# The last group of a two-layer gated transformer kernel taken in two halves, with the dispatch weights spread by TensorE

## What was changed

Three parts. (1) In the last group, everything from the merge to the store (merge, out1, norm, gate, up4, down4, out) is done per half h of two batch elements (256 tokens), the first half beginning after mix 1 among the probs and mix of elements 2 and 3. (2) In that group the dispatch weights no longer go through DRAM: they are split in two float32r parts, turned by TensorE, and per expert pair one float32r matmul with a 32 x 128 selector writes the spread weights to a PSUM bank (bc), from which b_bc multiplies. The selector is put into wq_hi by GpSimd. Groups 0 to 2 keep the DRAM way. (3) In the order of pieces for all groups, k1 and the first value block(s) of the next group's layer 1 ("e") move in among down4 of the group before; some pieces (c3T, c3s, gather, norms, q) change place, and so do some banks.

```diff
-        STEP_B_BANKS = [("k1", 5), (("xT", 1), 6), (("v1", 0), 7), ("q1", 5), (("v1", 1), 6), (("v1", 2), 7), (("v1", 3), 7)]
+        STEP_B_BANKS = [("k1", 5), (("v1", 0), 6), (("xT", 1), 6), (("v1", 1), 7), ("q1", 5), (("v1", 2), 7), (("v1", 3), 7)]
...
+            if b == 0:
+                use("c3T", 0)
             for i in range(2):
                 use(("av", b, i), 2 + i)
             use(("den", b), 4)
-            if b == 0:
-                use("c3T", 4)
...
-        for name, bk in [("mix", 7), ("mix_n", 5), ("mix_t", 6), ("o1", 5), (("xT", 2), 7), ("lgT", 5), ("lg", 5)]:
-            tail_use(name, bk)
-        for i, name in enumerate(up4_order):
-            tail_use(name, [6, 7, 5][i % 3])
-        tail_use("down4", 7)
+            if b % 2:
+                tail_use(("mix", b // 2), 7)
+        for h, banks in enumerate([[4, 4, 4, 4, 4, 4, 4], [5, 6, 5, 7, 6, 6, 6]]):
+            for name, bk in zip(["mix_n", "mix_t", "o1", ("xT", 2), "lgT", "lg", "dT"], banks):
+                tail_use((name, h), bk)
+            for i in range(EB + 2 * SB):
+                tail_use((TAIL_UP4[i], h), [0, 1, 2][i % 3])
+            for i in range(EB):
+                tail_use((("bc", i), h), [4, 3][i % 2])
+        for h in range(2):
+            tail_use(("down4", h), [5, 7][h])
...
         def head_steps():
-            yield from [("b_turn3",), ("b_k1",), ("b_kmask",), ("a_q", 2), ("b_q1",), ("a_q", 3), ("b_v1", 0), ("b_vd", 0), ("a_xb",), ("n_load",)]
+            yield from [("b_turn3",), ("b_kmask",), ("a_q", 2), ("b_q1",), ("b_v1", 1), ("b_vd", 1), ("a_q", 3), ("a_xb",), ("n_load",)]
...
         def boundary_steps():
...
-            yield from [("a_k", 2), ("f_late", 3), ("f_g2", 0), ("a_k", 4), ("f_g2", 1), ("a_k", 5), ("f_g2", 2), ("a_k", 6), ("f_g2", 3), ("b_k1",)]
-            yield from [("f_down2",), ("f_ln3_stats",), ("a_q", 3), ("b_v1", 0), ("a_q", 7), ("a_k", 3), ("a_k", 7), ("b_kmask",), ("b_xbias",), ("f_ln3",)]
+            yield from [("a_k", 2), ("f_late", 3), ("e_k1",), ("f_g2", 0), ("a_k", 4), ("f_g2", 1), ("a_k", 5), ("f_g2", 2), ("a_k", 6), ("f_g2", 3)]
+            yield from [("e_v1", 0), ("f_down2",), ("e_v1", 1), ("f_ln3_stats",), ("e_vd", 0), ("a_q", 3), ("a_q", 7), ("a_k", 3), ("a_k", 7)]
...
         def end_steps():
...
-            for i in range(EB):
-                yield ("b_down4", i)
-                if i + 2 < EB:
-                    yield ("b_bc", i + 2)
-                if i == 1:
-                    yield from [("a_down2",), ("a_ln3_stats",)]
-                if i == 3:
-                    yield from [("a_ln3",), ("n_split", 1)]
+            yield from [("b_down4", 0), ("b_bc", 2), ("b_down4", 1), ("b_bc", 3), ("b_bc", 4), ("b_bc", 5), ("a_down2",), ("a_ln3_stats",)]
+            yield from [("b_down4", 2), ("b_down4", 3), ("b_bc", 6), ("b_bc", 7), ("a_ln3",), ("n_split", 1), ("b_down4", 4), ("e_k1",)]
+            yield from [("b_down4", 5), ("e_v1", 0), ("b_down4", 6), ("b_down4", 7), ("e_vd", 0)]
             yield from [("b_out",), ("a_table",)]
...
         def tail_steps():
...
-            for b in range(GB):
-                if b + 1 < GB:
-                    yield ("b_exp", b + 1)
-                yield from [("b_probs", b), ("b_sums", b)]
-                if b + 2 < GB:
-                    yield from [("b_scores", b + 2), ("b_shift", b + 2)]
-                yield ("b_mix", b)
-            for piece in end_steps():
-                if piece[0][0] == "b":
-                    yield piece
+            for b in range(2):
+                yield from [("b_exp", b + 1), ("b_probs", b), ("b_sums", b), ("b_scores", b + 2), ("b_shift", b + 2), ("b_mix", b)]
+            yield from [("b_exp", 3), ("b_probs", 2), ("b_merge", 0), ("b_sums", 2), ("b_mix", 2), ("b_merge_turn", 0), ("b_probs", 3), ("b_out1", 0)]
+            yield from [("b_ln4_stats", 0), ("b_sums", 3), ("b_mix", 3), ("b_merge", 1), ("b_ln4", 0), ("b_turn4", 0), ("b_merge_turn", 1), ("b_xt_lo", 0)]
+            yield from [("b_gate", 0), ("b_out1", 1), ("b_up4", 0, 0), ("b_ln4_stats", 1), ("b_gate_turn", 0), *[("b_up4", i, 0) for i in range(1, EB - 2)]]
+            yield from [("b_ln4", 1), ("b_up4", EB, 0), ("b_up4", EB + 1, 0), ("b_turn4", 1), ("b_gate_pick", 0), ("b_up4", EB + 2, 0), ("b_xt_lo", 1)]
+            yield from [("b_gate", 1), ("b_up4", EB + 3, 0), ("b_up4", EB - 2, 0), ("b_gate_turn", 1), ("b_dT", 0), ("b_up4", EB - 1, 0)]
+            ups = iter([name[1] for name in TAIL_UP4])
+            yield from [("b_up4", next(ups), 1), ("b_bc", 0, 0), ("b_down4", EB, 0), ("b_bc", 1, 0), ("b_down4", EB + 1, 0)]
+            for i in range(EB):
+                yield from [("b_down4", i, 0), *[("b_bc", i + 2, 0)][:EB - 2 - i], ("b_up4", next(ups), 1)]
+                if i == 2:
+                    yield ("b_gate_pick", 1)
+                if i == 5:
+                    yield ("b_dT", 1)
+            yield ("b_out", 0)
+            yield from [("b_up4", i, 1) for i in ups]
+            yield from [("b_bc", 0, 1), ("b_down4", EB, 1), ("b_bc", 1, 1), ("b_down4", EB + 1, 1)]
+            for i in range(EB):
+                yield from [("b_down4", i, 1), *[("b_bc", i + 2, 1)][:EB - 2 - i]]
+            yield ("b_out", 1)
...
 # GpSimd, b_xbias: the selector
+                if in_tail(t):
+                    wait_moved(pool, ("q", PAIRS - 1), t)
+                    pool.tensor_copy(wq_hi[0:2 * E].rearrange("p (e n) -> p e n", n=64),
+                                     unit_sel[:].bitcast(F32).unsqueeze(2).broadcast_to([2 * E, E, 64])).then_inc(s_sel, 1)
...
 # TensorE
+            def b_bc(t, i, h=None):
+                if h is None:
+                    return
+                if i == 0:
+                    pe.wait_ge(s_sel, 1)
+                    wait_moved(pe, ("dT", h), t)
+                wait_free(pe, (("bc", i), h), t)
+                pe.matmul(bank((("bc", i), h), t)[:, 0:TOK // 2], wq_hi[0:2 * E, i * P:(i + 1) * P],
+                          dparts_T[:, tokens(h)], start=True, stop=True).then_inc(full_of((("bc", i), h), t), 1)
...
 # VectorE, b_bc in the tail
+                    wait_full(dve, (("bc", i), h), t)
+                    wait_moved(dve, (("up4", i), h), t)
+                    dve.tensor_tensor(hid[:, i, c], bank((("bc", i), h), t)[:, 0:TOK // 2], hid[:, i, c], ALU.mult)\
+                        .then_inc(moved_of((("bc", i), h), t), 1)
...
 # b_kmask, on GpSimd and on ScalarE
+                if t > 0:
+                    wait_full(pool, "down4", t - 1)
```

More of the change, by code:

```diff
@@ L240, in gated_layers @@
         use("down4", 7)
+        TAIL_UP4 = [name for name in up4_order if name != "dT"]
         tail_uses = {}
@@ L485, in run @@
                 schedule(order, {"n": 1, "a": 0, "b": None})
-            schedule(boundary_steps(), {"m": 2, "n": 1, "f": 0, "a": 1, "b": 0})
+            schedule(boundary_steps(), {"m": 2, "n": 1, "f": 0, "a": 1, "b": 0, "e": 0})
             for t in range(G - 1):
-                groups = {"n": t + 2 if t + 2 < G else None, "a": t + 1, "b": t}
+                groups = {"n": t + 2 if t + 2 < G else None, "a": t + 1, "e": t + 1, "b": t}
                 if t > 0:
@@ L547, in a_c3, with b_out @@
                     load_b(t + 1)
-            def b_out(t):
-                wait_moved(sp, "down4", t)
-                sp.dma_start(out[bass.ds(t * GB, GB)].rearrange("b p d -> p b d"), x_out[:]).then_inc(sems["out_stored"], 16)
+            def b_out(t, h=None):
+                wait_moved(sp, of("down4", h), t)
+                rows = bass.ds(t * GB + elements(h)[0], len(elements(h)))
+                sp.dma_start(out[rows].rearrange("b p d -> p b d"), x_out[:, rows_of(h)]).then_inc(sems["out_stored"], 16)
             def a_rden(t, b):
@@ L840, in a_ln2_stats, with ln_stats, ln_apply @@
                 ln_stats(t, 0, x1, "wo")
[L842 to L845, removed]
+            def ln_stats(t, w, src, made_by, h=None):
+                wait_moved(dve, of(made_by, h), t)
+                for b in elements(h):
+                    last = dve.bn_stats(b_stat[:, b, :], src[:, b, :])
+                last.then_inc(sems["b_bn"], 1)
+                wait(dve, "b_bn", t, w + 1 + nth(h))
                 dve.memset(wait_cell[:], 0.0)
-                for b in range(GB):
+                for b in elements(h):
                     last = dve.bn_aggr(b_mv[:, b, :], b_stat[:, b, :])
                 last.then_inc(sems["b_stats"], 1)
-            def ln_apply(t, w, src):
-                wait(dve, "b_rstd", t, w + 1)
-                for b in range(GB):
+            def ln_apply(t, w, src, h=None):
+                wait(dve, "b_rstd", t, w + 1 + nth(h))
+                for b in elements(h):
                     last = dve.tensor_scalar(b_nrm[:, b, :], src[:, b, :], b_mv[:, b, 0:1], b_rs[:, b:b + 1], ALU.subtract, ALU.mult)
@@ new lines, in b_xt_lo, with b_gate_turn @@
+            def b_xt_lo(t, h=None):
+                c = tokens(h)
```

(161 more changed lines are left out.)

263 lines of the change are left out of this document (129 added, 134 removed).

## What the kernel has to compute

```python
def reference(x, ctx, g_xattn, g_ffn, ...):
    # layer 0: 16 heads of 64, scores clipped to +-11; then the unit-wise MLP
    x = x + tanh(g_xattn[0]) * L0_xattn(layernorm(x), ctx)
    x = x + tanh(g_ffn[0]) * L0_ffn(layernorm(x))
    # layer 1: 16 heads of 8, head h sees every STRIDE[h]-th key
    x = x + tanh(g_xattn[1]) * L1_xattn(layernorm(x), ctx)
    # mixture of experts on the normed x
    return x + tanh(g_ffn[1]) * L1_ffn(layernorm(x))

def L1_ffn(x, gate_w, w1, w2, sfc1, sfc2, sfc3):      # E=16 experts, H=64, 2 chosen
    shared = (silu(x @ sfc1.T) * (x @ sfc2.T)) @ sfc3.T            # 256 wide
    top_w, idx = top_k(x @ gate_w.T, 2); top_w = softmax(top_w)
    dispatch[token, idx] = top_w                                   # T x E, rest zero
    h = silu(einsum('td,ehd->teh', x, w1))                         # E*H = 1024 wide
    return einsum('teh,te,edh->td', h, dispatch, w2) + shared
```

## Where the time went without the edit

| | before |
|---|---|
| median of 3 runs | 446.6 us |
| the profiled execution's own time | 446.44 us |
| its span | 444.7 us |
| mean granted TensorE clock | 0.957 |
| PE busy | 382.3 us (86%), 3459 matmuls |
| PEld (weight loads) busy | 303.0 us (68%) |
| DVE busy | 264.2 us (59%) |
| ACT busy | 226.6 us (51%) |
| POOL busy | 77.3 us (17%) |

### Profiler output for the unedited kernel

The page is one execution under the profiler, slowest core; times in us unless marked ns, Lnnn a source line. Parts: engine busy times, 40 slices in busy tenths (PEclk is TensorE's granted clock), DMA queues, the critical chain, the costliest instruction groups (busy, mean ns, idle before and its releaser), DMA issues.

```text
span 444.7 us, 8827 instructions
## 1 busy us (share of the span) xinstructions
PE 382.3 (86%) x3459; PEld 303.0 (68%) x3459; DVE 264.2 (59%) x837; ACT 226.6 (51%) x390; POOL 77.3 (17%) x139
## 2 busy tenths in 40 slices
PE   0699988887999999899999997999998998663876
PEld 0578877365679876777879767787887766452666
DVE  3646945336797755557796835555886555843333
ACT  2567544652756584355766571576562742432420
POOL 3803003040300131400300301401001313001000
PEclk9999999999999999999999999999999999685688
DMA  6832331002011116010223062001120260000062
GB/s 188 216 82 56 73 92 46 2 0 49 25 50 52 47 44 151 25 46 4 72 51 95 0 148 46 25 1 50 49 77 23 52 141 25 1 0 0 1 150 67
DMA packets 24512, 25.79 MB, mean 58 GB/s; under 512 B 6088, under 2 KB 18008, under 8 KB 24344
## 3 DMA queue, kind: packets, MB, share of 16 engines
q1 hardware_dynamic: 24472, 25.23, 22.8%
HBM read 23.91 MB, written 1.31 MB: 57 GB/s over the span
## 4 chain that ended last, share of the span: by engine, by line
PE 59%; DVE 19%; ACT 10%; DMA 4%; issue 3%; POOL 3%; SPq 2%; DVEq 0%
PE ps L1196 8%; PE ps L1203 8%; PE ps L1200 7%; PE ps L1197 7%; PE ps L1508 5%; PE ps L1323 4%; PE ps L1295 4%; PE ps L1312 3%; PE ps L1420 3%; PE ps L1334 3%; PE ps L1437 3%; DVE b_nrm L854 2%; ACT kT L1112 2%; DVE mx L913 2%; DVE p L926 2%
## 5 line engine op out<-in xcount | busy, mean ns | idle before, releaser
L1508 PE MATMUL ps<-down_w,hid 128*128 128x128 f32 x320 | 42.6, 292 | 10.5 <-DVE hid L1009 10.5
L1508 PEld LDWEIGHTS ps<-down_w,hid 128*128 128x128 f32 x320 | 39.9, 204 | 15.1 <-DVE hid L1009 11.8
L659 POOL TENSOR_TENSOR b_rs<-b_mv,eps 128x4 f32<-128x4 f32 x12 | 5.2, 437 | 220.5 <-DVE b_mv L848 220.5
L1099 ACT COPY qT<-ps 128x512 f32<-128x512 f32 x32 | 18.7, 585 | 39.7 <-PE ps L1323 39.7
L1093 ACT ACTIVATE probs<-ps 120x512 f32<-120x512 f32 x64 | 33.0, 602 | 4.8 <-PE ps L1295 4.8
L913 DVE TENSOR_REDUCE mx<-ps 128x4 f32<-128x480 f32 (+1 forms) x64 | 20.6, 386 | 20.5 <-PE ps L1420 20.4
L1295 PE MATMUL ps<-qT,kT 64*120 64x128 f32 x512 | 32.2, 275 | 0.2
L814 DVE TENSOR_SCALAR probs<-probs 120x512 f32<-120x512 f32 x64 | 25.9, 432 | 10.4 <-ACT probs L1093 8.9
L1334 PE MATMUL ps<-wo_s,qT 128*128 128x128 f32 x256 | 30.8, 276 | 1.3 <-DVE qT L825 1.3
L1295 PEld LDWEIGHTS ps<-qT,kT 64*120 64x120 f32 x512 | 29.1, 180 | 3.6 <-issue 3.6
L1323 PE MATMUL ps<-probs,v 120*64 120x128 f32 x512 | 30.9, 274 | 0.0
(11 more groups left out here) (221 smaller groups left out, 873.5 us busy)
## 6 DMA issues: line engine op xcount, KB each, us to landing
rb<-rden_rows SPq DMA_DIRECT2D x32, 256.0 KB, 3.9
qT<-disp_rows SPq DMA_DIRECT2D x24, 256.0 KB, 5.2
probs<-disp_rows SPq DMA_DIRECT2D x8, 256.0 KB, 7.1
c_in<-in_ctx_dram SPq DMA_DIRECT2D x8, 240.0 KB, 3.9
x_in<-in_x_dram SPq DMA_DIRECT2D x4, 256.0 KB, 3.3
kT<-in_L_xattn_Wkv_dram SPq DMA_DIRECT2D x1, 1024.0 KB, 8.3
hid<-in_L_ffn_w_dram SPq DMA_DIRECT2D x2, 512.0 KB, 5.7
out_dram<-xs SPq DMA_DIRECT2D x4, 256.0 KB, 2.3
```

What stands on the lines that cost most here:

```text
L1508: last = pe.matmul(bank("down4")[:, b * D:(b + 1) * D], hid[:, i, b * N:(b + 1) * N], down_w[:, i, :], start=(i == EB and b == 0), stop=(i ...
```

## Expected

TensorE was taken as the bound up to about 380 us, then a serial chain through all engines for one group; 446.6 - 4 (halves, DRAM trip) - 3 (filled waits) - 1.5 (tail) = 438.1 us, predicted 438, range 431 to 444.

## Timing with the edit

Change in run time: -4.9%.

| | before | after |
|---|---|---|
| median | 445.95 us (4 runs, 444.62 to 447.62) | 424.55 us (4 runs, 422.15 to 425.36) |
| ratio | | 0.9507, 95% interval 0.9464 to 0.9549 |
| the profiled execution's own time | 446.44 us | 422.15 us |
| its span | 444.7 us | 420.4 us |
| mean granted TensorE clock | 0.957 | 0.992 |

A forecast was written before the change was run, and what follows sets the result against it.

The forecast's parts named there:

- k1 and a value block fill TensorE's waits for the dispatch products at the group ends, 3 us: Group ends: moved k1 and value block fill TensorE's waits, two or so per group, counted 1 us for each of three groups.
- k1 out of the last group's chain, 1.5 us: Tail: the copy of k, 0.67 us, and the masking behind it leave the chain, 1.5 us less.
- The net of the halves and the missing DRAM trip, 4 us: Last group: overlapping halves and no DRAM trip, against 8.5 us more TensorE work, net 4 us less.
- A half pass bound by its weight load of 0.19 us, so 5.3 us more TensorE work: Last group: 72 half passes, each set by its weight load, cost some 14 us instead of 8.3 us.
- the spreading matmul: Last group: 16 small matmuls spread the dispatch weights at 0.19 us each, 3 us more TensorE work.
- The clock, left out of the sum: Last group: half clock named only as risk, extra instructions eating the overlap, 449 us; slower by over 1% had chance 0.05.

## Looking back

### Why the prediction was wrong

The forecast said faster, 438 us, range 431 to 444; measured were 424.55 us. The direction was right. The main cause of the outcome is not the part that the change is named for: with the new orders and banks alone, and the last group's merge to store in one piece through DRAM as before, the kernel took 424.96 us, all but 0.4 us of the gain of 21.4 us, with runs that overlap those of the changed kernel. By the traces two things make it up. TensorE no longer waits for VectorE at the boundary (where the first group's layer 0 hands over to the loop) and at the group ends: 13.0 us up to the eviction that closes group 2, which came at 357.88 and not at 370.90 us. And the last group ran 8.3 us shorter (62.05 for 70.34 us): 2.1 us of it because its scores start earlier; the rest goes with a granted clock of 0.86 in place of 0.73. What the clock is worth was measured by itself in the kernel before: held at 1.00 by filler, it brought 7.9 us.

Point by point:

- **k1 and a value block fill TensorE's waits for the dispatch products at the group ends, 3 us: the gain ahead of the last group was 12.7 us.** This is the step that failed most, in size and in mechanism. Its own reading, two or so waits per group of about 1.2 us, makes some 7 us over three groups; it entered 3. The traces have 2.7, 2.7 and 2.1 us for these waits before, and list none after. And the filling was not needed to remove them: with k1 and the value block put behind the last down4 block again, down4 still ran without a wait for the products, because VectorE now makes them earlier; the kernel took 427.98 us, 3.4 more. The prediction also read only the group ends, and never the boundary, which the diff rewrites. There TensorE waited 2.8 us for value evictions (vd), 2.1 of them for one that stood in VectorE's queue behind clamps, row maxima, subtractions and a reciprocal. With the orders of the boundary and of the products put back, and the new banks kept, waits of 2.08, 0.96 and 0.44 us came back in the first of these stages alone, and the kernel took 434.72 us, 10.2 more.
- **k1 out of the last group's chain, 1.5 us: right.** From the closing eviction to the first row maximum it was 6.69 us before (370.90 to 377.59) and 4.62 us after (358.23 to 362.85), 2.1 us less.
- **The net of the halves and the missing DRAM trip, 4 us: on top of the new orders it was 0.4 us by the medians.** What they would bring with all the old orders wasn't run. Spreading over whole tiles without halves took 430.10 us, where the trip took 424.96 us. Of those 5 us, 3.6 arose ahead of the gate, in pieces that both kernels share, at a clock of 0.77 against 0.94. From there on the two took the same 32.9 us: eight matmuls of 0.42 us in the chain ate what the trip had cost.
- **A half pass bound by its weight load of 0.19 us, so 5.3 us more TensorE work: wrong.** Half passes follow each other every 0.12 us in the changed kernel, and so do their weight loads, though each is still shown with 0.19 us. The duration of a load in the profile is not its pace. At 0.12 us 72 half passes take 8.6 us, and 36 full ones at 0.23 us took 8.3. The Trainium skill, "TensorE: Matmul & The Clock Gate", section "Step-by-step: what each phase is for", says that the next tile's weights load while the present matmul runs. The trace agrees for these passes (0.12 us), and not for the spreading matmul, whose load starts together with it. That one was mis-sized the other way: 0.31 us of the chain for 256 columns, not 0.19.
- **The clock, left out of the sum: the second failed step.** The rows showed TensorE at half clock from 400 to 410 us, and the text named that as a risk, but no term gave it back. The kernel before with 106 filler matmuls in the last group's waits, and nothing else changed, took 438.77 against 446.66 us: 7.9 us. The clock of that stretch (from the closing of group 2 to the last eviction) was 0.73 before, 0.94 after, 0.86 with the orders alone, 1.00 with the filler. The Trainium skill, same page, section "What's actually happening", says that the gate passes half or all of the pulses by how busy TensorE has been, and that the point of the change differs from run to run. The trace agrees: stretches at 0.50 and at 1.00, and mean clocks of 0.964 to 0.98 over four runs of one kernel (428.37 us at 0.964, 423.97 to 425.13 us at 0.976 to 0.98).

What stays open: why the new orders alone raise the clock of the last group from 0.73 to 0.86, when its waits are nearly those of before. Two kernels that run the same pieces up to the gate got there in 29.10 and 32.71 us, at different clocks, so a part of any such difference may be where the clock happens to fall. Of the middle gain 5.3 us were not given to a single move. The halves and the spreading were never run with all the old orders, so their worth there isn't known; with two of these orders put back, the last group in halves took 62.91 us, against 70.34 in the kernel before. With filler and the old tail the kernel took 423.12 us, the changed one 424.55, with runs that overlap, so whether the halves bring a microsecond at one clock isn't shown either.

### What to carry to other kernels

Read the list of TensorE's waits for every stretch that a diff touches, not only for the one that it is named for. In a kernel where each engine works through a fixed list, an eviction that stands behind unrelated long operations costs the matmul engine its whole wait. Here the moves ahead of the last group were worth 12.7 us, and halving its tile and taking a visible chain through DRAM out added 0.4. Where a serial chain leaves TensorE idle and the granted clock falls, price the clock by itself: put filler matmuls into the waits and measure, before the chain is restructured. And size a matmul by the distance from the end of one to the end of the next, never by the duration of its weight load.

### What the runs showed of the hardware

Three things were not expected. Filler work made a latency-bound stretch 9.7 us shorter (70.34 to 60.64 us), while the granted clock rose from 0.73 to 1.00.

A float32r pass of 256 columns with 128-row weights takes 0.12 us in a stream, but a float32r matmul of 256 columns with 32-row weights between float32 blocks takes 0.31 us, and one of 512 columns 0.42 us, where a 512-column pass takes 0.23 us:

```profile
413.18 0.18 PEld L1598 LDWEIGHTS ps<-xt_hi,wq_hi 32*128 32x128 f32 x1
413.18 0.38 PE L1598 MATMUL ps<-xt_hi,wq_hi 32*128 32x256 f32 x1
413.49 0.52 PEld L1613 LDWEIGHTS ps<-down_w,hid 128*128 128x128 f32 x4
```

Around it the weight load is not hidden: it starts with the matmul, and the next load starts only 0.31 us later. The pass behind it pays as well. In the changed kernel's chain the same float32r pass (L1282, 128 rows, 256 columns) takes 0.32 us right behind a spreading matmul and 0.12 us right behind a float32 block:

```profile
405.22 0.31 PE ps L1598
405.53 0.32 PE ps L1282
...
406.30 0.45 PE ps L1613 x4
406.75 0.12 PE ps L1282
```

So a change of type alone, in that direction, costs nothing like it, and the small row count is the likelier cause; a spreading matmul with 128 rows was not tried.

And the granted clock of the same pieces differed between kernels that were alike up to that point (29.10 against 32.71 us), so differences of 3 us in such a stretch need a look at the clock first.
